# Cross-attention in fp32: the K projection by Strassen's seven products

### What is the reference?

```python
Q = (x @ W_Q)   # x (1024, 128), W_Q (128, 1024): 16 heads of 64
K = (c @ W_K)   # c (6404, 128)
V = (c @ W_V)
scores = einsum('bhqd,bhkd->bhqk', Q, K) / sqrt(64)
attn = softmax(scores)
context = einsum('bhqk,bhkd->bhqd', attn, V)
out = context @ W_O + x
return layernorm(out)           # (1, 1024, 128), all fp32
```

### What was edited?

For pairs 1 to 7 and the 12 full blocks of K (84 blocks), a block of 512 keys is computed as two Strassen products: the weights of the pair (128x128) and 256 keys of the context are cut in two by two, and seven products of 64x64 by 64x128 replace eight. A block has 14 matmuls of 128 columns in place of four of 512. They come in two rounds: `seven_first` (kind "r", 8 matmuls, two on each tile) and, two steps later, `seven_second` (kind "k", 6 matmuls: four on the tiles of one row half, two on those of the other; even and odd blocks swap the halves). ScalarE copies three products between partition halves (`cross`), and VectorE makes five operations of a block (`take_seven`) in place of one. The forms of the context (sums and differences of its pieces) are made once by GpSimd during pass 0, stored in DRAM and loaded again for each block; those of the weights are made by GpSimd once for each pair. V moves from the second to the third step of a block; rounds r and V come behind the step's `product` in place of ahead of it. VectorE adds the sums of a step one step later than before (SUMS_AHEAD is 1, it was 2), and the keys of a block end up in another order, which `product` makes up for by its choice of V's chunk.

```diff
+    NEXT_STEPS = (0, 36, 38, 40, 41, 42, 44, 45)
+    SUMS_AHEAD = 1
@@ work_at
+            if by_seven(pair, at // 4 + 2) and at % 4 in (0, 2):
+                return ("rk"[at % 4 // 2], pair, at // 4 + 2)
             if at >= 0 and at % 4 == 0 and at // 4 + 2 < BLOCKS:
                 return ("k", pair, at // 4 + 2)
-            if at >= 2 and at % 4 == 2 and at // 4 + 2 < BLOCKS:
+            if at >= 2 and at % 4 == (2 if t == 0 else 3) and at // 4 + 2 < BLOCKS:
                 return ("v", pair, at // 4 + 2)
-        elif pair + 1 < PAIRS and c in (0, 36, 38, 40, 42, 44):
-            n = (0, 36, 38, 40, 42, 44).index(c)
-            return (("q", "q", "k", "v", "k", "v")[n], pair + 1, (0, 1, 0, 0, 1, 1)[n])
+        elif pair + 1 < PAIRS and c in NEXT_STEPS:
+            n = NEXT_STEPS.index(c)
+            return ("qqrkvrkv"[n], pair + 1, (0, 1, 0, 0, 0, 1, 1, 1)[n])
@@ GpSimd
+            def form_keys(b):
...
+                nc.gpsimd.tensor_tensor(out=forms[one, :, 0:2, :], in0=as_is[one, :, :, :], in1=turned[one, :, :, :],
+                                        op=ALU.add).then_inc(c_form_step, 1)
...
+            for b in range(FULL_BLOCKS):
+                form_keys(b)
@@ TensorE
+            def seven_first(found):
+                _, pair, b = found
+                n, one, two = seven_index(pair, b), b % 2, 1 - b % 2
+                main, extra, m1 = seven_slots(b)
+                pe.wait_ge(work_ready, READY[found] - 1)
+                pe.wait_ge(w_forms_ready, pair)
+                pe.wait_ge(c_forms_loaded[n % 2], 16 * (n // 2 + 1))
+                for i in range(2):
+                    g = part(1 - i)
+                    nc.tensor.matmul(main[g, 0, 1, :], w_form(one, 0, 1 - i), form(one, pair, b, i, 0), start=True, stop=True)
+                    nc.tensor.matmul(extra[g, 0, :], w_form(two, 5, i), form(two, pair, b, i, 2), start=True, stop=True)
+                for i in range(2):
+                    h = part(i)
+                    at = pair * P + i * DH
+                    nc.tensor.matmul(main[h, 1, 1, :], wk_sb[part(one), at:at + DH], form(one, pair, b, i, 1),
+                                     start=True, stop=True)
+                    last = nc.tensor.matmul(m1[h, :], w_form(two, 3, i), form(two, pair, b, i, 0), start=True, stop=True)
+                last.then_inc(work_done, 1)
+            def seven_second(found):
...
+                pe.wait_ge(crossed_ready, 3 * (n + 1))
+                for i in range(2):
+                    nc.tensor.matmul(extra[part(i), 1, :], w_form(two, 4, i), form(two, pair, b, i, 1), start=True, stop=True)
+                for i in range(2):
+                    at = b * BK + 2 * i * P
+                    nc.tensor.matmul(main[part(i), 1, 0, :], w_form(one, 1, i), form(one, pair, b, i, 2), start=True, stop=True)
+                    last = nc.tensor.matmul(main[part(1 - i), 0, 0, :], w_form(one, 2, 1 - i), ctx_all[part(one), at:at + P],
+                                            start=True, stop=True)
+                last.then_inc(work_done, 1)
...
+            def behind(found, u):
+                return found[0] in "rv" and by_seven(found[1], 0) and u % FULL_CHUNKS > 0
...
-                elif found is not None:
-                    work(found)
+                elif found is not None and not behind(found, u):
+                    project(found)
                 product(u)
+                if found is not None and behind(found, u):
+                    project(found)
@@ ScalarE
+            def cross(pair, b):
+                n = seven_index(pair, b)
+                act.wait_ge(work_done, COUNT["r", pair, b])
+                if n > 0:
+                    act.wait_ge(work_ready, READY["k", pair - (b == 0), (b - 1) % FULL_BLOCKS])
+                apart = w_ps[:, :, :].rearrange("p r (s k) -> p (r s) k", k=P)[:, 1 + b % 2 * 2:6 + b % 2 * 2:2, :]
+                for half in range(2):
+                    nc.scalar.activation(crossed[part(1 - half), 1:4, :], apart[part(half), :, :],
+                                         ACT.Copy).then_inc(crossed_ready, 1)
+                nc.scalar.activation(crossed[:, 0, :], seven_slots(b)[2], ACT.Copy).then_inc(crossed_ready, 1)
@@ VectorE
+            def take_seven(found):
...
+                dve.wait_ge(crossed_ready, 3 * (n + 1))
+                nc.vector.tensor_tensor(out=crossed[:, m4, :], in0=crossed[:, m4, :], in1=crossed[:, 0, :],
+                                        op=ALU.subtract).then_inc(crossed_summed, 1)
+                dve.wait_ge(crossed_summed, 2 * n + 1)
+                nc.vector.tensor_tensor(out=crossed[:, 0, :], in0=crossed[:, m3, :], in1=crossed[:, m1, :],
+                                        op=ALU.subtract).then_inc(crossed_summed, 1)
+                dve.wait_ge(crossed_summed, 2 * (n + 1))
+                dve.wait_ge(work_done, COUNT[found])
+                nc.vector.tensor_tensor(out=target[:, :, 0, :], in0=both, in1=main[:, :, 0, :],
+                                        op=ALU.subtract).then_inc(seven_step, 1)
+                nc.vector.tensor_reduce(out=target[:, :, 1, :], in_=main.rearrange("p j s k -> p j k s"), axis=AX.X,
+                                        op=ALU.add)
+                dve.wait_ge(seven_step, n + 1)
+                nc.vector.tensor_tensor(out=target[:, :, 0, :], in0=target[:, :, 0, :], in1=extra,
+                                        op=ALU.subtract).then_inc(work_ready, 1)
...
-                if u + AHEAD < UNITS:
-                    add_sums(u + AHEAD)
+                if u + SUMS_AHEAD < UNITS:
+                    add_sums(u + SUMS_AHEAD)
```

More of the change, by code:

```diff
@@ L65, in cross_attention_kernel @@
     TURN_STEP, FOLD_STEP, INV_STEP = 2, 4, 9
+    NEXT_STEPS = (0, 36, 38, 40, 41, 42, 44, 45)
+    SUMS_AHEAD = 1
+    KEY_OF = ((3, 2, 0, 1), (1, 0, 2, 3))
+    NORM_STEP, W_FORMS_STEP = 13, 20
+    LEFT_BEHIND = 7
+    FORM_COLS = 2 * 3 * P
     assert NQH == 2 and BLOCKS == 13 and TAIL_CHUNKS == 3 and QT == 8
@@ L75, in place, with by_seven, seven_index, key_chunk @@
         return t, u - t * FULL_CHUNKS
+    def by_seven(pair, b):
+        return pair > 0 and 0 <= b < FULL_BLOCKS
+    def seven_index(pair, b):
+        return (pair - 1) * FULL_BLOCKS + b
+    def key_chunk(t, c, head):
+        if by_seven(t // 2, c // BLOCK):
+            return c - c % BLOCK + KEY_OF[head][c % BLOCK]
+        return c
     def work_at(t, c):
@@ L103, in cross_attention_kernel @@
             COUNT[found] = len(COUNT) + 1
+            READY[found] = READY[before] + (before[0] != "r") if len(COUNT) > 1 else 1
+            before = found
     ctx = ExitStack()
@@ L159, in cross_attention_kernel @@
         g_row = k_all[:, 0:KEY_COLS]
[L160 to L166, removed]
+        c_forms = sb("c_forms", [P, 2, FORM_COLS])
+        w_forms = sb("w_forms", [P, 6, 2 * DH])
+        crossed = sb("crossed", [P, BLOCK, P])
+        forms_dram = nc.dram_tensor("forms_dram", [FULL_BLOCKS, P, FORM_COLS], F32, kind="Internal").ap()
+        g_all = c_forms[:, :, :].rearrange("p s n -> p (s n)")
+        g_w = g_all[:, 0:3 * P].rearrange("p (n d) -> p n d", n=3)
+        g_q = g_all[:, 3 * P:4 * P]
+        g_k = g_all[:, 4 * P:4 * P + BK]
+        g_v, g_p, g_pT, g_acc = (g_all[:, n * P:(n + 1) * P] for n in range(8, 12))
         g_max = sb("g_max", [P, 1])
@@ L209, in cross_attention_kernel @@
         limits_done = sem("limits_done")
+        turned_ctx_loaded = [sem(f"turned_ctx_loaded{i}") for i in range(2)]
+        c_form_step = sem("c_form_step")
+        c_forms_ready = sem("c_forms_ready")
+        c_forms_stored = [sem(f"c_forms_stored{i}") for i in range(2)]
+        c_forms_loaded = [sem(f"c_forms_loaded{i}") for i in range(2)]
+        turned_w_loaded = sem("turned_w_loaded")
+        w_forms_ready = sem("w_forms_ready")
+        crossed_ready = sem("crossed_ready")
+        crossed_summed = sem("crossed_summed")
+        seven_step = sem("seven_step")
         left_zeroed = sem("left_zeroed")
@@ L265, in spread_wide, with turned_ctx, form, w_form @@
             return v_wide[part(head), :].rearrange("p (n m) -> p n m", n=PAIRS)[:, :, head * LEFT:(head + 1) * LEFT]
+        def turned_ctx(b):
+            return attn[:, PAIRS - 1, b % 2 * QH:(b % 2 + 1) * QH]
+        def form(half, pair, b, i, n):
+            at = (3 * i + n) * P
+            return c_forms[part(half), seven_index(pair, b) % 2, at:at + P]
+        def w_form(half, n, i):
+            return w_forms[part(half), n, part(i)]
+        def seven_slots(b):
+            other = w_ps[:, 1 - b % 2, :].rearrange("p (n k) -> p n k", k=P)
+            pair_at, m1_at = (2, 1) if b % 2 == 0 else (0, 3)
+            return (w_ps[:, b % 2, :].rearrange("p (j s n) -> p j s n", j=2, s=2),
+                    other[:, pair_at:pair_at + 2, :], other[:, m1_at, :])
         def banks_of(found):
@@ L362, in load_left, with load_turned @@
```

(159 more changed lines are left out.)

23 lines of the change are left out of this document (12 added, 11 removed).

### What did one profiled run look like?

How to read it: one execution, slowest core, us unless ns; L and a number is a source line. 1 busy time by engine, 2 the same in 40 slices (tenths; PEclk the granted TensorE clock), 3 DMA queues, 4 the chain that set the end, 5 groups by cost and what they waited for, 6 DMA issues and landing times.

```text
span 1599.3 us, 39500 instructions
## 1 busy us (share of the span) xinstructions
PE 1590.5 (99%) x17484; PEld 1073.0 (67%) x17484; DVE 1314.6 (82%) x1229; ACT 835.4 (52%) x828; POOL 64.2 (4%) x41
## 2 busy tenths in 40 slices
PE   9999999999999999999999999999999999999998
PEld 4576677766777667766677666776677766777435
DVE  7788788887888788887798878988789887888877
ACT  4445554555545555456544565445654455544653
POOL 0001000010000001000010000000000000000100
PEclk9999999999999999999999999999999999999999
DMA  4000000000000000000000000000000000000000
GB/s 162 3 2 9 1 2 9 2 10 1 10 2 1 10 1 10 2 1 9 1 10 2 2 9 2 10 2 2 9 1 10 2 9 2 1 10 2 9 2 15
DMA packets 13006, 14.26 MB, mean 9 GB/s; under 512 B 4784, under 2 KB 8624, under 8 KB 12832
## 3 DMA queue, kind: packets, MB, share of 16 engines
q1 hardware_dynamic: 12544, 11.36, 2.3%
q10 hardware_dynamic: 288, 0.33, 0.1%
HBM read 10.60 MB, written 0.59 MB: 7 GB/s over the span
## 4 chain that ended last, share of the span: by engine, by line
PE 98%; DVE 1%; ACT 0%; issue 0%; DVEq 0%; ACTq 0%
PE o_ps L484 44%; PE s_ps L467 42%; PE w_ps L549 6%; PE w_ps L532 5%; PE s_ps L616 0%; DVE inv_sum L943 0%; DVE y L976 0%; DVE stats L963 0%; PE w_ps L564 0%; DVE y L959 0%; PE w_ps L607 0%; DVE inv_sum L809 0%; DVE sums L835 0%; DVE limits L985 0%; DVE k_all L809 0%
## 5 line engine op out<-in xcount | busy, mean ns | idle before, releaser
L728 ACT ACTIVATE probs<-s_ps 128x1024 f32<-128x1024 f32 x801 | 822.5, 1027 | 737.1 <-PE s_ps L467 737.1
L835 DVE TENSOR_TENSOR sums<-sums,probs 128x1024 f32<-128x1024 f32 x785 | 968.0, 1233 | 213.7 <-ACT probs L728 205.5
L484 PE MATMUL o_ps<-probs,v_all 64*64 64x512 f32 x6408 | 942.9, 589 | 0.0
L467 PE MATMUL s_ps<-q_sb,k_all 64*64 64x512 f32 x6408 | 942.8, 589 | 0.0
L467 PEld LDWEIGHTS s_ps<-q_sb,k_all 64*64 64x64 f32 x6408 | 447.8, 133 | 238.9 <-issue 39.0
L484 PEld LDWEIGHTS o_ps<-probs,v_all 64*64 64x64 f32 x6408 | 424.8, 133 | 204.9 <-issue 33.6
L532 PEld LDWEIGHTS w_ps<-wv_sb,ctx_all 64*64 64x64 f32 x3176 | 122.4, 132 | 30.6 <-issue 1.7
L809 DVE TENSOR_REDUCE k_all<-w_ps 128x512 f32<-128x1024 f32 (+2 forms) x104 | 122.8, 1181 | 16.0 <-PE w_ps L549 14.9
L809 DVE TENSOR_REDUCE v_all<-w_ps 128x512 f32<-128x1024 f32 (+2 forms) x103 | 121.8, 1182 | 15.8 <-PE w_ps L532 15.7
L532 PE MATMUL w_ps<-wv_sb,ctx_all 64*64 64x128 f32 x3176 | 120.0, 269 | 0.1
L549 PE MATMUL w_ps<-ctx_all,wk_sb 64*64 64x512 f32 (+2 forms) x832 | 119.3, 573 | 0.0
(11 more groups left out here) (85 smaller groups left out, 119.5 us busy)
## 6 DMA issues: line engine op xcount, KB each, us to landing
inv_sum<-inv_dram SPq DMA_DIRECT2D x30, 128.0 KB, 2.9
ctx_all<-in_ctxT SPq DMA_DIRECT2D x11, 256.0 KB, 5.1
quad_rows<-quad_sums SPq DMA_DIRECT2D x60, 4.0 KB, 1.8
x_sb<-in_x SPq DMA_DIRECT2D x1, 512.0 KB, 10.1
wo_sb<-in_wo SPq DMA_DIRECT2D x1, 512.0 KB, 11.3
left_rows<-p_left SPq DMA_DIRECT2D x30, 8.0 KB
inv_left<-inv_dram SPq DMA_DIRECT2D x30, 8.0 KB
wq_sb<-in_wq SPq DMA_DIRECT2D x1, 448.0 KB, 6.4
```

The source lines that it names most:

```text
L467: last = nc.tensor.matmul(s_ps[part(half), u % 2, head * QH:(head + 1) * QH], k_all[part(head), c * P + half * DH:c * P + (half + 1) * DH] ...
L484: last = nc.tensor.matmul(o_ps[part(head), rows, :], v_all[part(rows), c, part(head)], probs[part(rows), u % RING, head * QH:(head + 1) * QH],
L728: nc.scalar.activation(probs[:, u % RING, :], s_ps[:, u % 2, :], ACT.Exp, scale=SCALE).then_inc(probs_ready, 1)
L835: nc.vector.tensor_tensor(out=sums[0:rows, t % 2, :], in0=sums[0:rows, t % 2, :], in1=probs[0:rows, u % RING, :], op=ALU.add).then_inc(sum ...
```

### How fast was the old version?

| | |
|---|---|
| median of 3 runs | 1601.09 us (1600.38 to 1601.5) |
| the profiled execution's own time | 1601.11 us |
| its span in the trace | 1599.3 us |
| TensorE (PE) busy | 1590.5 us, 99% of the span |
| VectorE (DVE) busy | 1314.6 us, 82% |
| ScalarE (ACT) busy | 835.4 us, 52% |
| GpSimd (POOL) busy | 64.2 us, 4% |
| granted TensorE clock | 0.999 |

### What did the forecast say?

The prediction took TensorE to bound the kernel everywhere, busy 99% of the span, with VectorE waiting for it. Its sum was 1601 - 6 (saving on TensorE) + 2 (VectorE falling behind) = 1597 us, range 1589 to 1611.

### Faster or slower?

Slower: a run takes 0.9% more time than it did.

The changed kernel took 1615.31 us (median, 1614.49 to 1616.58) beside 1600.74 us for the kernel before: a ratio of 1.009 with a 95% interval of 1.0078 to 1.0102. It is slower by 14.6 us.

What follows compares the result with a forecast made beforehand.

Steps and rivals of the forecast that it cites:

- The saving on TensorE: K's blocks: 14 pieces in place of 16 save 0.107 us in each of 84, 9.0 us; 6 us counted.
- The length of the new takes: VectorE's take of a K block: two subtractions, two of twice their size and a reduction, 2.1 us, was 1.22.
- VectorE's falling behind: First steps of a pass: V and the next round wait for VectorE's takes, 0.3 us in each of seven passes.
- two of these jobs: First steps of a pass: the transposition and the folding of the sums, some 1.2 us each on VectorE.
- GpSimd's forms in pass 0 have idle time to lie in: Pass 0: GpSimd's making of the forms fits into idle time; no cost was added to the sum.
- ScalarE's copies: ScalarE's copies have idle time to lie in; no cost was added to the sum.
- The strongest way to the other side: Whole kernel: halves don't drift, nothing saved, VectorE's backlog costs TensorE 1.3 us in each of seven passes; 1610 us; slower 0.33.

Runs made afterwards that it cites:

- the first experiments: Against the changed kernel: the five take operations on 8 of 128 columns, 1597.28 us; full K blocks by eight products in the new schedule, 1608.53 us.

### Why was the prediction wrong?

The main cause of the 14.6 us: VectorE's five operations for each block of K, 2.09 us in place of one reduction of 1.22, make it slower than TensorE in the blocks of four steps that hold one more job, and TensorE waits there. With the five operations cut to 8 of 128 columns, and all else as in the changed kernel, the time fell from 1615.3 to 1597.3 us, below the kernel before (1600.9). Another 5.0 us came from the moved schedule, where the tail block of K follows the last full block of V too closely: with the tail alone put one step later the changed kernel took 1610.4 us. With both, 1592.7 us. Taken off one after the other, this makes 8.2 us saved, 18.0 us lost to the long takes and 4.6 us (5.0 us when taken off first) lost at the tail. From the first product of the second pass to the last product of the kernel, the traces give 7.7, 18.4 and 5.4 us for the same three; what lies ahead of and behind this stretch differs by up to 2 us from trace to trace.

- **The saving on TensorE, forecast at 6 us of a possible 9.0: right in its mechanism, too small.** It was argued that row halves of the array may drift apart, so that an even and an odd block together save a round. They do: in undisturbed blocks the product behind a round starts on one half before the other half has finished, a first round adds 0.44 us, and the interval with the second shrinks by 0.52 and 0.58 us by turns. With the waits taken away the whole kernel was 8.2 us faster than before, 7.7 us of it in the passes. Discounting it to two thirds had no ground in a row. The Trainium skill says in "TensorEngine Tiling (Array Packing)", section "Key Properties", that different tiles can load weights and multiply in parallel, as they operate independently. The trace agrees: a product's first matmul starts at 424.96 us, ahead of the round's last pieces on the other row half at 425.06 and 425.08 us.
- **The length of the new takes, forecast at 2.1 us: right**, 2.09 us measured.
- **VectorE's falling behind, forecast at 0.3 us in each of seven passes, 2 us: this step failed.** It cost 18.0 us, some 2.6 us for each of the seven pairs. The sum set 8.2 us of VectorE against 8.5 us of TensorE for four steps and so saw it just fit. But that sum is for a block without any other job, and it fits there: such blocks show 7.63 us busy in 8.46 and no wait. In the first 16 steps of the pass every block has one more job of about a microsecond (the transposition, the fold, the inversion, an addition held up by GpSimd), and three of the four blocks then ask 8.67 to 9.33 us of VectorE, against some 8.5 us of TensorE: 0.73 to 0.82 us of wait each, 0.37 us at the first round of step 4, and 0.32 us once in the second pass. The second rounds behind these waits give part of it back: they took 1.95 us in place of the 2.03 to 2.06 us with the short takes. The prediction named two of these jobs but priced them together at 0.3 us, as if the quiet blocks' idle time could pay for them. The trace of the kernel before had the warning: in the block with the fold VectorE was already busy for 8.49 of 8.59 us, and 0.87 us more had no place there.
- **That idle time can't be moved from block to block.** V has to wait for the take of K and the next round for the take of V in every block, as all use the same two banks. With the fold and GpSimd's scaling made short, the waits at steps 7 and 15 vanished, and the one at step 11 stayed (3.37 us from product to product, where 2.59 is undisturbed). My own theory behind the first experiments, one backlog carried through the pass, fell with this and with one more run: 0.9 us given back to VectorE at the start of a pass, by cutting short the addition of GpSimd that held VectorE up, shortened the pass by 0.31 us only (1613.7 us where 1609 was expected), since VectorE then waited 0.60 us for the second round. No run shows what the time would be with these jobs moved into the quiet blocks.
- **What was left out: the tail (the last block of K, of 256 keys), for which the prediction has no term.** Between the last full V of K's blocks and the tail of K there was 3.4 us of other matmuls before, and one group of scores, 0.86 us, after; V's take alone lasts 1.22. The wait, 0.78 us in each of seven pairs, stood in the diff, not in a row, and showed with eight products in the new schedule as well (1608.5 us, 7.7 us above the kernel before).
- **"GpSimd's forms in pass 0 have idle time to lie in": right to within a microsecond.** Pass 0 takes 113.15 us in the changed kernel's trace and 113.14 in that of the kernel before, but 113.8 to 113.9 in those of the experiments, which have the same pass 0; there TensorE waits once, 0.6 to 0.7 us, for a take. ScalarE's copies had idle time too: with them left in place and the takes cut short, the tail's was the only wait in pairs 1 to 7.
- **The strongest way to the other side, 1610 us by halves that don't drift and 1.3 us of backlog in each pass: right in direction, wrong in its first half.** The halves drift, and the waits are 3.8 us in each pair, the tail's included. That 1610 lies near the 1615.3 us measured is luck: it leaves out some 8 us of saving and most of the waits.

### What carries over to other kernels?

Where one engine sets the pace and another follows closely on shared buffers, compare their work for each stretch between two waits on these buffers, at the stretch with the most jobs, and not by the mean of a pass: VectorE, busy for 86% of the span, held up the pace here in three of twelve blocks of a pass. A saving on the pacing engine also shortens every other engine's time in the same stretch, so price both sides: here the block got 0.1 us shorter on TensorE and 0.87 us longer on VectorE. And list for each moved piece of work what now lies between the last reader of its buffer and its first writer; a move by one step cost 5 us.

### What was not expected of the hardware?

VectorE's addition of two operands in SBUF and GpSimd's addition hold each other up, and in these traces the one that starts first keeps its time. In the kernel before VectorE started first, and GpSimd paid, ending 1.1 us after VectorE's addition:

```profile
410.46 1.22 DVE L835 TENSOR_TENSOR sums<-sums,probs 128x1024 f32<-128x1024 f32 x1
411.59 1.22 DVE L809 TENSOR_REDUCE k_all<-w_ps 128x512 f32<-128x1024 f32 x1
```

```profile
410.69 2.12 POOL L436 TENSOR_TENSOR o_b<-o_a,o_b 128x512 f32<-128x512 f32 x1 [62.59 <-ACT o_a L756]
```

In the changed kernel GpSimd starts first, takes 1.59 us, and of VectorE's next two additions (3.44 us together, 2.55 us with GpSimd's cut short) the first lasts until 1.1 us after GpSimd's end:

```profile
412.87 3.44 DVE L1103 TENSOR_TENSOR sums<-sums,probs 128x1024 f32<-128x1024 f32 x2
```

```profile
412.31 1.59 POOL L556 TENSOR_TENSOR o_b<-o_a,o_b 128x512 f32<-128x512 f32 x1 [59.74 <-ACT o_a L1000]
```

The same is seen beside GpSimd's scaling in steps 12 to 15, where three additions take 4.76 us in place of 3.87 and TensorE waits. The reduction that reads PSUM, at 411.59, ran beside GpSimd in its usual 1.22 us. The Trainium skill has this in "SBUF — State Buffer", section "Who interferes with whom": a VectorE instruction with two inputs in SBUF contends with a GpSimd instruction that reads SBUF, and whichever issues first holds up the other. The trace agrees on both, with 2.12 against 1.59 us for GpSimd and 3.44 against 2.55 us for VectorE.
